# Token loads of the next chunk issued by GpSimd, two groups per transfer, in a fused S4D and gated convolution kernel

## The chip, the cores and the metric

The kernel runs on all 8 cores of one Trainium2 chip. Each core computes one of the 8 batch rows and the cores exchange nothing. The metric is the device time of the slowest core in microseconds (us). The kernel before takes 722.83 us, the median of 3 runs from 722.48 to 724.43.

## The reference

The input x has shape (8, 64, 161, 400): batch, channel C, frequency F, time T. For every batch row and every time step:

```
u  = S4D along the 64 channels, per frequency (a causal convolution of length 64), then GELU
u  = Wout u + bout over the 161 frequencies, GLU:  u[:161] * sigmoid(u[161:])
x1 = u + x
g  = sigmoid(Wg . layernorm(x1; w0, b0) + bg)       # 1x1 convolution over channels
v  = layernorm((Wi . x1 + bi) * g; w1, b1)          # both norms over C and F, per time step
y  = conv of v over frequency, 3 taps, 64 -> 64 channels, + bc
```

Both norms use the sample standard deviation (ddof 1) plus 1e-8.

## The kernel before

**Tiles.** The 400 time steps ("tokens") are cut in 4 chunks of 100 (`TK`). The 161 frequencies form 81 pairs, the pairs form 21 groups (`NG`) of 4 pairs, the last with one. Two layouts are in use: channels of a pair on 128 partitions (`xring`, `parts`, the output ring), and tokens on 100 partitions (`z`, `x1`). x comes from HBM twice: by channels in `xring`, for the S4D convolution, and by tokens into `x1`, for the residual.

**Stages of a chunk.** (1) Mixing: `z` is transposed, multiplied by Wout in float32 split in high and low parts, made into GLU values, and GpSimd adds them to `x1` in place (`add`, L518). (2) Gating: `x1` is transposed back, multiplied by the gate weights and Wi; VectorE writes the gated product over `x1`. (3) Last phase: statistics, then for each group g the normed `x1` is transposed on TensorE (`v_channels`, L894, semaphore `v_transposed`), scaled by VectorE (L1285), rounded to its high part by ScalarE (L685), its low part is made by GpSimd (L544), and TensorE convolves group g - 2 (`conv`, L919). VectorE adds the bias (L1298) into an output ring of 3 groups and SyncE stores it (L373). The norms of even groups are on VectorE (L1273), those of odd groups on ScalarE (L689).

**Work of the next chunk in this one.** The S4D units of chunk j + 1 (`s4d`, L770) are spread over the stages of chunk j: units 0 to 5 early, units 6 to 9 while the statistics of the last phase are made, unit 10 and 11 at g = 1 of the last phase (behind the transposes of groups 0 and 1), units 12 to 20 one per step from g = 10. Their input is a ring `xring` of 7 group slots, loaded in three units of 2, 2 and 3 groups. The load of groups 11 to 13 (600 KB, L360) fills the slots of groups 4 to 6, and so waits until unit 6 has run (`s4d_done`).

**The order of SyncE's queue.** SyncE issues all these DMAs in one written order. In the last phase, for each `step` from 0: the loads of `xring` that are placed at this step (at step 1: groups 11 to 13, 14 and 15, 16 and 17), then the store of group step - 3, then `load_tokens(j + 1, step)`. That function waits until group `step` of `x1` has been transposed for the last time, and overwrites it with the tokens of the next chunk, in two transfers: rows 0 to 95, and rows 96 to 99.

**The order of GpSimd.** For each group: the low part, and behind groups 6, 9 and 12 two gate low parts of the next chunk (`gate_low`, L498). Then the next chunk's mixing: small low parts (`low`, L507), and the 32 `add`s. The first `add` waits for all tokens (`tokens_in`).

Of the kernel before, what the change touches and what calls it, by code (L numbers as in the profile page):

```python
# [12 lines left out]
B, C, F, T = 8, 64, 161, 400  # L13
# [3 lines left out]
TK = T // NCHUNK  # L17
# [5 lines left out]
GP = 4  # L23
NG = -(-PAIRS // GP)
# [6 lines left out]
GSLOTS = 3  # L31
OSLOTS = 3
VSLOTS = 4
TOKEN_PARTS = NG
TOKEN_ROWS = (0, 96, TK)
FIRST_LATE = 11
GATE_AT = (6, 9, 12)
FIRST_GATES = 6
# [64 lines left out]
def conv_seq_program(nc, xc, xt, ssm, packed, w_rest, gate_in, bi_rows, out):  # L103
    ctx = ExitStack()
    with ctx:
# [10 lines left out]
        x1 = sb("x1", [P, 2 * PAIRS, C])  # L116
# [103 lines left out]
        F_EARLY = 2 * GP * FIRST_LATE  # L220
# [39 lines left out]
        tokens_in = sem("tokens_in")  # L260
# [3 lines left out]
        first_tokens_in = sem("first_tokens_in")  # L264
# [29 lines left out]
        v_transposed = sem("v_transposed")  # L294
# [43 lines left out]
        def _(sp):  # L338
# [20 lines left out]
                dst = xring[:, slot:slot + n, :, :].rearrange("p s m t -> p (s m) t")[:, 0:n_pairs, :]  # L359
                sp.dma_start(dst, xc[j, :, GP * g:GP * g + n_pairs, :]).then_inc(x_in[u], 16)  # L360

            def load_tokens(j, g):

                f0, f1 = 2 * GP * g, min(F, 2 * GP * (g + 1))
                sp.wait_ge(v_transposed, NG * (j - 1) + g + 1)
                for r0, r1 in zip(TOKEN_ROWS, TOKEN_ROWS[1:]):
                    sp.dma_start(x1[r0:r1, f0:f1, :], xt[j, r0:r1, f0:f1, :]).then_inc(tokens_in, 16)

            def store(j, g):

                n = pairs_of(g)
# [9 lines left out]
            for r in range(1, XROUNDS):  # L381
                q0 = r * XSLOTS * GP
                n_pairs = min(XSLOTS * GP, PAIRS - q0)
                sp.dma_start(x_first[r][:, 0:n_pairs, :], xc[0, :, q0:q0 + n_pairs, :]).then_inc(first_x_in[r], 16)
            sp.dma_start(x1[0:TK, F_EARLY:F, :], xt[0, :, F_EARLY:F, :]).then_inc(tokens_in, 16)


            def toeplitz(part):
# [24 lines left out]
            for j in range(NCHUNK):  # L413
                more = j + 1 < NCHUNK
                if more:
                    for u in range(len(XUNITS)):
                        load_x(j + 1, 0, u)
                    for u in range(len(XUNITS) - 1):
                        load_x(j + 1, 1, u)
                for step in range(NG + 3):  # L420
                    if more and step == 1:
                        load_x(j + 1, 1, len(XUNITS) - 1)
                    for u, (slot, n) in enumerate(XUNITS):
                        before = XSLOTS + slot + n - 1
                        if more and step == (before - LEAD if before >= EARLY else 1):
                            load_x(j + 1, 2, u)
                    if step >= 3:
                        store(j, step - 3)
                    if more and step < NG:
                        load_tokens(j + 1, step)  # L430

            for s in range(OSLOTS):
                sp.wait_ge(out_stored[s], stored(NCHUNK, 0))
# [2 lines left out]
        def _(pool):  # L436
# [66 lines left out]
            def chunk(j, tail):  # L503
# [6 lines left out]
                def add(s):  # L510

                    if s == 0:
                        pool.wait_ge(tokens_in, 16 * (2 * TOKEN_PARTS * j + 1))
                        if j == 0:
                            pool.wait_ge(first_tokens_in, 16)
                    pool.wait_ge(glu_ready, NSUB * j + s + 1)
                    dst = x1[0:TK, 0:F, 2 * s:2 * s + 2]
                    pool.tensor_tensor(dst, dst, glu[s % 2][0:TK].rearrange("p c f -> p f c"),  # L518
                                       ALU.add).then_inc(residual_added, 1)
# [21 lines left out]
                for g in range(NG):  # L541
                    n = pairs_of(g)
                    pool.wait_ge(v_high_ready, NG * j + g + 1)
                    pool.tensor_tensor(vl[:, g % VSLOTS, 0:n, :], vw[:, g % 2, 0:n, :],  # L544
                                       vh[:, g % VSLOTS, 0:n, :].bitcast(F32), ALU.subtract).then_inc(v_low_ready, 1)
                    if not tail and g in GATE_AT:
                        gate_low(j + 1, GATE_AT.index(g))

# [838 lines left out]
```

## Time and profile before

| | |
|---|---|
| median of 3 runs | 722.83 us |
| the profiled execution | 722.09 us |
| spans of its cores | 712.8 to 720.0 us (cores 4 and 7: 720.0) |
| TensorE busy | 619.9 us, 86% of core 4's span |
| VectorE / ScalarE / GpSimd busy | 475.9 / 437.8 / 430.4 us |
| the DMA engines | 54.92 MB, mean 76 GB/s |
| mean granted TensorE clock | 0.967 to 0.974 |

All rows of the profile in this document are of core 4 where no other core is named. A span runs from a core's first to its last instruction; a core's span and the launch around it make the time, here 722.09 - 720.0 = 2.1 us more than the longest span. Times in a timeline count from the start of the span. "Idle before" in brackets is how long the engine had stood still and what ended it. "PE" is TensorE, "PEld" its weight loads, "DVE" VectorE, "ACT" ScalarE, "POOL" GpSimd, "SPq" the queue of SyncE. L numbers are lines of the kernel.

### The profile page before, as it was taken

The numbers are of one execution on the slowest core, as the hardware profiler recorded it, in microseconds if no ns is written. First come the engines' busy times: TensorE is split into PE (matmuls) and PEld (weight loads), VectorE is DVE, ScalarE is ACT, GpSimd is POOL, SyncE is SP. The second block draws the span as 40 slices with busy tenths as digits, with TensorE's granted clock in tenths as the row PEclk, the third lists the DMA queues.
The fourth block names the chain that finished last, engine by engine and source line by source line (L and its number), as shares of the span: only waits on it lengthen the run. The fifth ranks groups of instructions, "written<-read, shape, count | busy, mean of one in ns | idle before, by whom it ended". The sixth has DMA issues, their size and how long they took to land.

```text
span 719.8 us, 13655 instructions; the slowest of 8 cores (712.8 to 720.0 us)
## 1 busy us (share of the span) xinstructions
PE 617.8 (86%) x4744; PEld 591.0 (82%) x4744; DVE 475.3 (66%) x1010; ACT 438.1 (61%) x972; POOL 430.1 (60%) x484
## 2 busy tenths in 40 slices
PE   1067788999969999999969999999879999799698
PEld 1027688899958999999869899999879999789597
DVE  6992256668836567768746567768745577578766
ACT  2024647578846666678746666678746666288543
POOL 9422089936427579846437489746346499556354
PEclk9999989999989999999989999999999999899889
DMA  7719700010037730010047620000067400000023
GB/s 180 210 39 150 188 21 1 1 47 1 1 125 209 207 110 1 13 36 1 1 150 232 184 83 2 24 24 3 1 201 221 147 1 1 2 1 1 1 98 134
DMA packets 36773, 54.92 MB, mean 76 GB/s; under 512 B 15260, under 2 KB 26166, under 8 KB 36250
## 3 DMA queue, kind: packets, MB, share of 16 engines
q1 hardware_dynamic: 36370, 53.55, 26.3%
q8 instruction: 38, 0.62, 0.4%
q0 software_dynamic: 336, 0.51, 0.4%
q14 instruction: 29, 0.24, 0.1%
HBM read 37.11 MB, written 16.93 MB: 75 GB/s over the span
## 4 chain that ended last, share of the span: by engine, by line
PE 66%; DVE 12%; DMA 8%; POOL 6%; issue 3%; SPq 3%; ACT 2%; DVEq 0%; POOLq 0%
PE ps L919 11%; PE ps L845 6%; PE ps L770 5%; PE ps L846 5%; PE ps L847 5%; POOL x L518 5%; PE ps L807 4%; PE ps L812 4%; PE ps L808 4%; PE ps L809 4%; PE ps L830 4%; PE ps L894 4%; DMA x<-in_xt_dram 3%; PE ps L793 3%; PE ps L856 2%
## 5 line engine op out<-in xcount | busy, mean ns | idle before, releaser
L518 POOL TENSOR_TENSOR x<-x,turn 100x322 f32<-100x322 f32 x128 | 159.1, 1265 | 28.1 <-DVE turn L1200 18.5
L498 POOL TENSOR_TENSOR gates<-G,gates 64x256 fp32r<-64x256 f32 x168 | 119.5, 711 | 85.3 <-ACT gates L596 78.5
L544 POOL TENSOR_TENSOR parts<-turn,parts 128x400 fp32r<-128x400 f32 (+1 forms) x84 | 85.6, 1022 | 87.3 <-ACT parts L685 86.2
L1200 DVE TENSOR_TENSOR turn<-ps,turn 100x322 f32<-100x322 f32 x128 | 63.1, 494 | 71.0 <-ACT turn L605 63.9
L845 PE MATMUL ps<-gates,parts 128*100 128x256 f32 x324 | 96.3, 297 | 3.1 <-DVE parts L1218 1.7
L605 ACT ACTIVATE turn<-ps 100x322 f32<-100x322 f32 x128 | 56.2, 440 | 69.6 <-PE ps L812 69.4
L1285 DVE TENSOR_TENSOR turn<-ps,w1c 128x400 f32<-128x400 f32 (+1 forms) x84 | 46.9, 558 | 75.4 <-PE ps L894 74.4
L846 PE MATMUL ps<-gates,parts 128*100 128x256 f32 x324 | 92.0, 284 | 0.0
L847 PE MATMUL ps<-gates,parts 128*100 128x256 f32 x324 | 91.8, 283 | 0.0
L685 ACT ACTIVATE parts<-turn 128x400 fp32r<-128x400 f32 (+1 forms) x84 | 44.1, 526 | 77.3 <-DVE turn L1285 77.1
L770 PE MATMUL ps<-toep,xring 128*100 128x128 f32 x542 | 71.5, 283 | 22.2 <-DMA xring<-in_xc_dram 15.0
L807 PE MATMUL ps<-Wh,parts 128*100 128x322 f32 x256 | 83.9, 328 | 3.1 <-DVE parts L1190 2.3
L770 PEld LDWEIGHTS ps<-toep,xring 128*100 128x100 f32 x542 | 64.7, 174 | 23.6 <-DMA xring<-in_xc_dram 15.6
L812 PE MATMUL ps<-Wr,parts 101*100 101x322 f32 x256 | 80.3, 314 | 0.0
L808 PE MATMUL ps<-Wl,parts 128*100 128x322 f32 x256 | 80.1, 313 | 0.0
L809 PE MATMUL ps<-Wh,parts 128*100 128x322 f32 x256 | 79.9, 312 | 0.0
L919 PE MATMUL ps<-parts,Wself_h 128*128 128x400 f32 x168 | 66.1, 393 | 6.0 <-DVE turn L1298 5.1
L596 ACT ACTIVATE gates<-G 64x256 fp32r<-64x256 f32 x168 | 67.4, 401 | 2.1
L1258 DVE TENSOR_TENSOR x<-ps,turn 100x512 f32<-100x512 f32 (+1 forms) x84 | 56.2, 668 | 17.0 <-ACT turn L654 7.5
L646 ACT ACTIVATE parts<-ps 128x400 fp32r<-128x400 f32 (+1 forms) x84 | 41.0, 494 | 38.2 <-PE ps L830 38.1
L1182 DVE BATCH_NORM_STATS2 stats<-x 100x6 f32<-100x322 f32 x128 | 62.0, 487 | 2.4 <-POOL x L518 2.4
L654 ACT ACTIVATE turn<-ps,rstd 100x512 f32<-100x512 f32 (+1 forms) x84 | 56.0, 671 | 10.2 <-PE ps L858 8.3
(144 smaller groups left out, 1585.7 us busy)
## 6 DMA issues: line engine op xcount, KB each, us to landing
out_dram<-turn SPq DMA_DIRECT2D x80, 200.0 KB, 2.6
x<-in_xt_dram SPq DMA_DIRECT2D x60, 192.0 KB
xring<-in_xc_dram SPq DMA_DIRECT2D x20, 400.0 KB, 5.0
xring<-in_xc_dram SPq DMA_DIRECT2D x7, 600.0 KB, 5.5
x<-in_xt_dram SPq DMA_DIRECT2D x1, 2200.0 KB
x<-in_xt_dram SPq DMA_DIRECT2D x1, 1825.0 KB
toep<-kdram SPq DMA_DIRECT2D x8, 224.0 KB, 7.9
G<-in_xc_dram SPq DMA_DIRECT2D x1, 1400.0 KB, 13.9
```

Source lines behind the costliest of these rows:

```text
L498: pool.tensor_tensor(gates[r, GL + at:GL + at + n, r], G[r, GP * g:GP * g + n, :], gates[r, GH + at:GH + at + n, r].bitcast(F32), ALU.subt ...
L518: pool.tensor_tensor(dst, dst, glu[s % 2][0:TK].rearrange("p c f -> p f c"), ALU.add).then_inc(residual_added, 1)
L544: pool.tensor_tensor(vl[:, g % VSLOTS, 0:n, :], vw[:, g % 2, 0:n, :], vh[:, g % VSLOTS, 0:n, :].bitcast(F32), ALU.subtract).then_inc(v_low ...
L770: ins = pe.matmul(ps[0:TK, conv_bank(j, g), P * i:P * i + P], x, toep[:, GP * g + i, :], start=True, stop=True)
L807: pe.matmul(o, zh[:, k, l, :], Wh[:, :], start=True, stop=False)
L808: pe.matmul(o, zh[:, k, l, :], Wl[:, :], start=False, stop=False)
L809: pe.matmul(o, zl[:, k, l, :], Wh[:, :], start=False, stop=False)
L812: ins = pe.matmul(o, zrT[0:KR, k, l, :], Wr[:, :], start=False, stop=True)
L845: pe.matmul(o, x1h[:, k % 2, i, :], high, start=(i % 2 == 0), stop=False, skip_group_check=True)
L846: pe.matmul(o, x1h[:, k % 2, i, :], low, start=False, stop=False, skip_group_check=True)
L847: ins = pe.matmul(o, x1l[:, k % 2, i, :], high, start=False, stop=False, skip_group_check=True)
L919: ins = pe.matmul(cols, w[:, :], v.rearrange("p n t -> p (n t)"), start=(m == 0), stop=(m == len(work) - 1), skip_group_check=True)
```

## The change

SyncE's `load_tokens` goes, with its wait for `v_transposed` at every step. GpSimd issues the same loads: behind the low part of every odd group (and of the last, group 20) it waits for `v_transposed` of that group and issues one DMA for the group before and this one, with all 100 rows. That makes 11 DMAs per chunk (ten of two groups, 400 KB, and one of group 20) where there were 42. The semaphore `tokens_in` counts only these; the loads of the first chunk's tokens count on `first_tokens_in`.

```diff
-TOKEN_PARTS = NG
-TOKEN_ROWS = (0, 96, TK)
+TOKEN_PARTS = -(-NG // 2)
@@ SyncE
-            def load_tokens(j, g):
-
-                f0, f1 = 2 * GP * g, min(F, 2 * GP * (g + 1))
-                sp.wait_ge(v_transposed, NG * (j - 1) + g + 1)
-                for r0, r1 in zip(TOKEN_ROWS, TOKEN_ROWS[1:]):
-                    sp.dma_start(x1[r0:r1, f0:f1, :], xt[j, r0:r1, f0:f1, :]).then_inc(tokens_in, 16)
-
@@
-            sp.dma_start(x1[0:TK, F_EARLY:F, :], xt[0, :, F_EARLY:F, :]).then_inc(tokens_in, 16)
+            sp.dma_start(x1[0:TK, F_EARLY:F, :], xt[0, :, F_EARLY:F, :]).then_inc(first_tokens_in, 16)
@@
                     if step >= 3:
                         store(j, step - 3)
-                    if more and step < NG:
-                        load_tokens(j + 1, step)
@@ GpSimd, the first add of a chunk
-                        pool.wait_ge(tokens_in, 16 * (2 * TOKEN_PARTS * j + 1))
-                        if j == 0:
-                            pool.wait_ge(first_tokens_in, 16)
+                        if j:
+                            pool.wait_ge(tokens_in, 16 * TOKEN_PARTS * j)
+                        else:
+                            pool.wait_ge(first_tokens_in, 16 * 2)
@@ GpSimd, last phase, behind the low part of group g
+                    if not tail and (g % 2 or g == NG - 1):
+                        f0, f1 = 2 * GP * (g - g % 2), min(F, 2 * GP * (g + 1))
+                        pool.wait_ge(v_transposed, NG * j + g + 1)
+                        pool.dma_start(x1[0:TK, f0:f1, :], xt[j + 1, :, f0:f1, :]).then_inc(tokens_in, 16)
                     if not tail and g in GATE_AT:
                         gate_low(j + 1, GATE_AT.index(g))
```

## Rows read from the trace of the kernel before

**Rows 1.** The cores: span and mean granted clock.

```profile
core 4: 720.0 us, clock 0.969
core 7: 720.0 us, clock 0.967
```

**Rows 2.** The waits: engine, line, releaser, us in total, times, longest.

```profile
SPq L367 <- PE ps L894: 184.4, 24, 54.3
...
PE ps L770 <- DMA xring<-in_xc_dram: 15.3, 3, 6.2
```

**Rows 3.** Timeline of chunk 1's last phase, its start: start us, us, engine, line.

```profile
355.62 3.71 PE L770 MATMUL ps<-toep,xring 128*100 128x128 f32 x32 [1.13 <-DVE x L1258]
...
360.63 0.70 SPq L367 DMA_DIRECT2D x<-in_xt_dram  x2
...
361.38 1.29 SPq L360 DMA_DIRECT2D xring<-in_xc_dram  x3
...
361.86 2.14 POOL L544 TENSOR_TENSOR parts<-turn,parts 128x400 fp32r<-128x400 f32 x2 [3.23 <-ACT parts L685]
...
366.79 1.92 PE L770 MATMUL ps<-toep,xring 128*100 128x128 f32 x8 [4.97 <-DMA xring<-in_xc_dram]
...
372.45 0.42 PE L919 MATMUL ps<-parts,Wself_h 128*128 128x400 f32 x1
```

**Rows 4.** Stages: us, PE, PEld, DVE, ACT, POOL busy, PE clock, DMA share, GB/s.

```profile
366.70:372.00 5.30, 5.21 (x28) 5.20 (x29) 1.78 (x4) 0.68 (x2) 1.06 (x1) 0.68 0.52 180
372.00:385.00 13.00, 11.64 (x82) 10.91 (x80) 9.99 (x19) 8.53 (x16) 9.80 (x11) 1.00 0.66 195
385.00:404.00 19.00, 19.00 (x151) 18.75 (x151) 10.06 (x20) 12.85 (x25) 10.47 (x12) 1.00 0.73 213
```

**Rows 5.** Core 7: stall and start of the third convolution, chunks 0 and 2.

```profile
208.79 1.89 PE L770 MATMUL ps<-toep,xring 128*100 128x128 f32 x8 [4.81 <-DMA xring<-in_xc_dram]
...
214.45 0.43 PE L919 MATMUL ps<-parts,Wself_h 128*128 128x400 f32 x1
...
527.89 2.03 PE L770 MATMUL ps<-toep,xring 128*100 128x128 f32 x8 [4.21 <-DMA xring<-in_xc_dram]
...
534.45 0.43 PE L919 MATMUL ps<-parts,Wself_h 128*128 128x400 f32 x1
```

**Rows 6.** Time to landing of L360's loads: three at 361.4, two at 462.2.

```profile
DMA to landing us min/median/max: 5.4/6.0/7.1
...
DMA to landing us min/median/max: 3.2/3.3/3.4
```

**Rows 7.** GpSimd's own DMAs during set-up (ns min/median/max), and VectorE's norms.

```profile
L484 POOL DMA_DIRECT2D Rg<-rdram x4: 567/572/589, 62.0 to 63.8; - x4
...
L476 POOL DMA_DIRECT2D rdram<-x x2: 836/1070/1304, 52.6 to 53.9; - x2
...
L1273 DVE TENSOR_SCALAR x<-x,rstd,nmr x44: 304/538/1331, 199.1 to 708.8; 100x512 f32<-100x512 f32 x40, 100x64 f32<-100x64 f32 x4
```

**Rows 8.** GpSimd and TensorE in the middle of chunk 1's last phase.

```profile
380.02 2.23 POOL L544 TENSOR_TENSOR parts<-turn,parts 128x400 fp32r<-128x400 f32 x2
...
381.99 0.42 PE L919 MATMUL ps<-parts,Wself_h 128*128 128x400 f32 x1 [1.02 <-DVE turn L1298]
...
389.77 1.05 POOL L544 TENSOR_TENSOR parts<-turn,parts 128x400 fp32r<-128x400 f32 x1 [1.27 <-ACT parts L685]
```

**Rows 9.** The end of chunk 1 and the start of chunk 2's mixing, in the timeline.

```profile
410.23 0.57 DVE L1298 TENSOR_TENSOR turn<-ps,obias 128x400 f32<-128x400 f32 x1 [2.54 <-DMA out_dram<-turn]
...
410.97 0.57 PE L793 MATMUL ps<-ident,turn 100*101 100x100 f32 x4 [1.06 <-DVE turn L1292]
...
414.69 2.48 POOL L518 TENSOR_TENSOR x<-x,turn 100x322 f32<-100x322 f32 x2 [3.59 <-DVE turn L1200]
```

**Rows 10.** Landing of GpSimd's last set-up DMA (L489, at 64.3), and that stretch.

```profile
DMA to landing us min/median/max: 9.8/9.8/9.8
...
60.00:69.00 9.00, 9.00 (x68) 9.00 (x69) 0.00 (x0) 4.63 (x8) 2.83 (x5) 0.82 0.96 143
```

## Prediction, written before the changed kernel was run

> **What bounds the kernel now.** I read the cores first. Cores 4 and 7 end last together at 720.0 us [rows 1]; both must get faster for the time to fall. Next the waits: TensorE is 86% busy, and its largest single cause of idling inside the chunks is the same in every chunk but the last: S4D matmuls (L770) wait 15.3 us in 3 waits for a load of `xring` [rows 2]. In the same view SyncE's queue stands 184.4 us before `load_tokens` (L367) until a transpose (L894) is done. That is idle queue time, harmless in itself, but everything written behind it in the queue waits too.
>
> The timeline shows that these two belong together [rows 3]. Units 6 to 9 run from 355.62, 32 matmuls in 3.71 us, so unit 6 has run by about 355.62 + 0.93 = 356.6, and from then the slots for groups 11 to 13 are free. The queue, however, stands at step 0 in `load_tokens(0)`. That passes only at 360.63, when group 0 is transposed, and takes 0.70 us for two issues; the load of groups 11 to 13 follows at 361.38. TensorE is ready for unit 11 at 366.79 - 4.97 = 361.8 and gets its data at 366.79. The load comes 4.8 us after its slots are free, and it has 200 KB of tokens ahead of it.
>
> The stall costs more than its length. Behind it the granted clock is 0.68 for 5.3 us [rows 4], so mostly the lower level, 1.2 GHz; before it TensorE had stood still for 5.0 us [rows 3]. From there to the convolution of group 2 takes 372.45 - 366.79 = 5.7 us.
>
> **What the change moves: the load of x.** SyncE's queue no longer stops at step 0. The load of groups 11 to 13 issues when unit 6 is done, at 356.6, and lands alone in the queue. Its time to landing was 5.4 to 7.1 us for the three loads issued together behind tokens, and 3.2 to 3.4 us for two 400 KB loads in a stretch with nothing else in flight [rows 6]. For 600 KB alone I take 3.4 us plus the other 200 KB at about 300 GB/s, 0.7 us: 4.1 us. It lands at 360.7, 1.1 us before TensorE wants it. The bounds are 3.2 us and 7.1 us (landing at 363.7, a stall of 1.9 us).
>
> How long is the way without the stall? Unit 11 takes 0.9 us (8 of the 32 matmuls in 3.71 us), three transposes of a group 0.35 each, two convolutions of six 400-column matmuls at the full clock 1.1 each (both from the steady part of the phase, where TensorE is 19.00 of 19.00 us busy at clock 1.00 [rows 4]): 4.2 us. The low parts of groups 0 and 1 are ready at 362.9 and 364.0 [rows 3]; the convolutions reach them at 363.1 and 364.5, so they hardly bind. Convolution 2 then starts at 361.8 + 4.2 = 366.0 in place of 372.45: 6.4 us.
>
> On core 7 the same subtraction, stalled start minus stall plus 4.2 against its convolution 2 [rows 5]: 214.45 - (208.79 - 4.81 + 4.2) = 6.3 in chunk 0 and 534.45 - (527.89 - 4.21 + 4.2) = 6.6 in chunk 2; the stall of chunk 1 is the same in kind and gives 6.7. Together 19.6 us. Core 4, with its first stall of 6.20 us, gains about 2 more. Core 7 sets the time then. Against the ideal I put 1 us in all for a landing that is a little late.
>
> **What it adds: 11 DMA issues per chunk on GpSimd.** The nearest rows are GpSimd's own DMAs: 0.57 us for each of four of 60 KB, and 0.84 to 1.30 us for stores cut in very many 128-byte pieces [rows 7]. A token DMA is 100 rows of 4 KB each, in number of pieces like the first: I take 0.6 us, between 0.57 and 1.30. The new wait for `v_transposed` costs nothing: the low part before it has used that transpose. Behind the DMA on GpSimd stand the next low part, which a convolution needs, and the gate lows.
> - Groups 10 to 19: low parts have 1.27 us of idle before each [rows 8], two per DMA; 0.6 hides, and even 1.3.
> - Groups 2 to 9: the steps without S4D units are shorter, and two gate lows follow groups 6 and 9. From 372 to 385 GpSimd is busy 9.80 of 13 us [rows 4]; the three DMAs of that stretch take 1.8 of the 3.2 left. Low part 7 ends at 381.1 and its convolution starts at 381.99 [rows 8]: a cover of 0.9 us. If issues were 1.3 us, 0.4 would show for each. VectorE's norms also lengthen when GpSimd is busy back to back (0.54 us alone, 1.33 at most [rows 7]), which held that convolution 1.02 us. I take 0.5 us per chunk, 1.5 in all; bounds 0 and 2 per chunk.
> - End of the phase: DMA (18, 19) stands before low part 20, DMA 20 stands before the first small low parts of mixing. With 0.6 each, some 0.2 us show; 0.5 in all.
>
> **The end of a chunk.** VectorE's bias add of group 19 waits 2.54 us for a store that shares the queue with the tokens, and through it TensorE idles 1.06 us [rows 9]. With the tokens in GpSimd's queue, stores stand behind nothing. Chunks 0 and 2 show less. A gain of 0.3 us per chunk, 1.0 in all; bounds 0 and 2.5, the whole wait in one chunk.
>
> The first `add` starts at 414.69 [rows 9], 1 us earlier in the new order. The last token DMA is issued near 408.4 of the old clock and has 5 us to land, which is what I expect under the stores and 1.4 MB of x. So no cost taken; its bound is in the rivals.
>
> The transfers themselves move the same bytes at a DMA share of 0.73 [rows 4]. The Trainium skill, "DMA: Bandwidth & Descriptors", section "Why a DMA increments its semaphore by 16 and not by 1", says a 100-partition transfer can spread over only 10 of the 16 engines where 96 rows take all 16 (with an exception for GpSimd's). No run here shows it for GpSimd; it would lift the share of ten engines to some 0.88, below full, and leaves the sum as it is.
>
> **Sum.** Core 7's span 720.0 - 19.6 + 1.0 + 1.5 + 0.5 - 1.0 = 702.4 us; with 2.1 us around it 704.5. The profiled 722.09 lies 0.7 below the median, so 705 us.
>
> **The rivals.**
> (a) Each issue takes 1.1 to 1.3 us. For: the 1.30 us row; and VectorE's norms, 10 in a chunk, may hold GpSimd's descriptor work for 0.54 us as the two engines hold each other already (1.33 against 0.54 [rows 7]). Against: four issues of 0.57 back to back. Price per chunk, with issue cost c: 4 (c - 0.9) + (c - 0.6) + c = 6c - 4.2, which is 2.4 to 3.6 us. Less the 2 us already in the sum: 705 + 5 to 9, so 712 us. The Trainium skill, "SBUF — State Buffer", section "Summary: rules for kernel authors", speaks for it: a DMA issued from GpSimd has its descriptors starved while VectorE is in a two-port mode, so issue from ACT or SP.
> (b) The x load lands as late as now after its issue, 5.4 to 7.1 us, because the load itself is slow with all cores loading: stalls of 0.2 to 1.9 us and part of the slow clock, 1.5 us per chunk on average: 709 us. Against: 400 KB in 3.3 us [rows 6].
> (c) The last token DMAs land as late as GpSimd's set-up DMA did, 9.8 us [rows 10]: 408.4 + 9.8 = 418.2, the first `add` starts 3.5 to 4.5 us late. GpSimd has some 2.4 us of idle left in the mixing to catch up: 1 to 2 us per chunk remain, 710 us. Against: that row's stretch has a DMA share of 0.96 [rows 10], the end of a chunk about 0.7.
> (d) Slower than before. GpSimd becomes the bound of the last phase: an issue, with descriptor work and VectorE's holds, takes 2 us or more. It decides where 6c - 4.2 exceeds the 6.2 us gained per chunk, so from c = 1.75 us; at c = 2.5 it costs 10.8 per chunk, 705 - 2 + 32 = 735 us. For: a low part every 1.46 us (convolution plus transposes) leaves GpSimd 0.4 us. Against: no row above 1.30.
> (e) The load isn't early after all, since another wait of the queue stands before it: about 722 us. I find none: the two x loads before it were issued in the gating stage.
>
> **How the numbers follow.** Forecast 0.62 (own range 699 to 709), (a) 0.12, (b) 0.09, (c) 0.07, (d) 0.08, (e) 0.02. The range must leave out no more than 2 in 10: 698 (nothing late, all of the end gained) to 714 holds the forecast and most of (a) to (c). About 0.3% (2 us) is what a measurement can tell from no change. Faster by more: 0.89; within: 0.03; slower: 0.08.
>
> **What would show it.** Right: no wait of L770 for `xring` above 1 us in any of three chunks; SyncE issues L360 some 5 us before the first L894 of the phase has freed group 0; the granted clock stays near 1.00 from there; eleven DMAs per chunk on GpSimd at about 0.6 us; low parts before convolutions with at most small waits; the first `add` released by VectorE, not by a DMA. Wrong: GpSimd's DMAs above 1 us and L919 waiting for L544; or the first `add` released by `in_xt_dram`; or L770 still waiting 2 us and more.

## The result, and the profile after

The changed kernel takes 702.82 us, the median of 4 runs from 702.15 to 705.52, against 723.55 us for the kernel before on the same chip (4 runs, 722.48 to 724.43): a ratio of 0.9721, interval 0.9691 to 0.9752. It is 20.7 us faster. The forecast was 705 us. Run again later beside other kernels it took 704.21 us, ratio 0.9727 (0.9703 to 0.9752). Now and then the cores of one die run at a lower clock, whatever the kernel, and the time is some per cent longer; such executions are left out of every time here.

All rows of after are of core 3, its slowest, where no other core is named. The lines have moved: S4D matmuls L770 are now L765, transposes L894 are L889, convolutions L919 are L914, the bias add L1298 is L1293, the norm L1273 is L1268, the low part L544 is L535, the x load L360 is L359, the store L373 is L365, the `add` L518 is L509. The new DMA is L540.

The cores come first, as in [rows 1]: span and mean granted clock.

```profile
core 3: 700.1 us, clock 0.980
core 6: 691.9 us, clock 0.983
core 7: 697.9 us, clock 0.983
```

Every core is faster, 692 to 700 us where it was 713 to 720, and the mean clock rose by 0.01. Core 7, for which the forecast was added up, took 697.9 us; the longest is now core 3. The waits answer to [rows 2] (engine, line, releaser, us in total, times, longest):

```profile
SPq L359 <- PE ps L765: 348.7, 20, 72.5
SPq L365 <- DVE turn L1293: 240.8, 79, 115.7
...
DVE turn L1293 <- DMA out_dram<-turn: 15.0, 11, 2.5
...
POOL x L509 <- DMA x<-in_xt_dram: 9.0, 1, 9.0
...
PE ps L914 <- POOL parts L535: 2.3, 2, 1.6
```

There is no longer a line that has S4D matmuls wait for a load of `xring`; it was 15.3 us in 3 waits. SyncE's x loads now wait for nothing but their slots, and its stores for nothing but the bias add. The only `add` released by a token load is in chunk 0, whose tokens this change does not touch. TensorE waits 2.3 us in all for low parts on this core and 0.7 us on each of the seven others, as on every core before, so the loads on GpSimd delay it little. One line has grown: VectorE's bias add waits 15.0 us for stores. It was 7.2 us on core 3 before, and over the cores it went from 4.6 to 7.2 us up to 6.6 to 15.0 us.

The start of chunk 1's last phase, in the timeline, answers to [rows 3] (start us, us, engine, line):

```profile
349.81 3.11 PE L765 MATMUL ps<-toep,xring 128*100 128x128 f32 x27
350.33 5.45 SPq L359 DMA_DIRECT2D xring<-in_xc_dram  x3
...
353.66 0.88 PE L889 MATMUL ps<-ident,x 100*128 100x100 f32 x8 [0.74 <-DVE x L1268]
...
354.38 1.91 PE L765 MATMUL ps<-toep,xring 128*100 128x128 f32 x16
...
355.46 2.17 POOL L535 TENSOR_TENSOR parts<-turn,parts 128x400 fp32r<-128x400 f32 x2 [3.23 <-ACT parts L680]
...
357.58 0.58 POOL L540 DMA_DIRECT2D x<-in_xt_dram  x1
...
358.18 1.06 POOL L535 TENSOR_TENSOR parts<-turn,parts 128x400 fp32r<-128x400 f32 x1
...
359.38 0.43 PE L914 MATMUL ps<-parts,Wself_h 128*128 128x400 f32 x1
```

SyncE issues the load of groups 11 to 13 at 350.33, while units 6 to 9 run and 3.3 us before the first transpose at 353.66. When TensorE comes to units 10 and 11 at 354.38, it runs all 16 matmuls in one piece; before, the eight of unit 11 stood 4.97 us. The new DMA at 357.58 lies between two low parts, as written. The load issued at 350.33 landed after (view of L359, window 350.2 to 350.9):

```profile
DMA to landing us min/median/max: 3.8/3.8/3.8
```

It landed at 354.1, 1.2 us before TensorE came to unit 11 at about 355.3. In chunk 2 the same load took 4.1 us.

The stages answer to [rows 4] (us, PE, PEld, DVE, ACT, POOL busy, PE clock, DMA share, GB/s). The first is the start of the phase, the second the steps without S4D units, the third the steady part:

```profile
353.50:359.00 5.50, 5.34 (x44) 5.26 (x45) 4.06 (x9) 4.37 (x9) 3.44 (x4) 1.00 0.56 154
359.00:372.00 13.00, 11.26 (x80) 10.52 (x78) 8.89 (x18) 7.65 (x15) 10.64 (x14) 1.00 0.74 217
372.00:391.00 19.00, 19.00 (x151) 18.75 (x150) 10.14 (x21) 13.35 (x25) 13.61 (x17) 1.00 0.69 211
```

The clock of 0.68 in the start is gone. In the steady part TensorE is 19.00 of 19.00 us busy in both kernels, with 151 matmuls in both, although GpSimd is now 13.61 us busy instead of 10.47. The new DMAs went into idle time of GpSimd there.

The DMAs of GpSimd (ns min/median/max, then times to landing) answer to [rows 7] and [rows 10]:

```profile
L540 POOL DMA_DIRECT2D x<-in_xt_dram x33: 553/570/628, 204.3 to 548.2; - x33
...
DMA to landing us min/median/max: 4.1/4.7/6.2
```

To see where the 20.7 us came from, I cut every trace into stages. The last phase of a chunk is counted from its first transpose to the first `add` of the next chunk. Within it, the bias adds of the groups mark the progress. These are medians over the 8 cores in us from the first transpose, worked out from the timelines:

| chunk, kernel | group 0 | 2 | 4 | 10 | 16 | next `add` |
|---|---|---|---|---|---|---|
| 0, before | 11.3 | 14.3 | 17.9 | 30.9 | 44.6 | 53.8 |
| 0, after | 5.0 | 8.0 | 12.7 | 24.6 | 38.3 | 47.4 |
| 1, before | 11.4 | 14.4 | 18.0 | 31.0 | 44.7 | 54.7 |
| 1, after | 5.0 | 8.0 | 13.0 | 24.6 | 38.3 | 47.6 |
| 2, before | 11.5 | 14.5 | 18.1 | 31.2 | 44.8 | 53.1 |
| 2, after | 5.0 | 8.0 | 12.7 | 24.7 | 38.3 | 47.0 |

The mean of the three phases over all cores fell from 53.8 to 47.6 us, so 6.3 us per chunk and 18.9 us in three (from unrounded values). All of it is there at group 0. The change then loses 1.1 to 1.4 us up to group 4, has it back by group 10, and the end is about as long as before: from group 16 to the `add` 9.2, 10.0 and 8.3 us before, 9.1, 9.3 and 8.7 us after. By means over the cores instead of medians it is 9.0 us before and 9.1 after.

The mean span fell from 717.1 to 696.4 us, by 20.7. The other 1.8 us are in stages that the change does not touch, above all the last chunk's mixing and gating (106.2 to 105.2) and what follows it (40.8 to 40.2). In the second run of the same kernel these two are 106.0 and 40.7, so I don't count them to the change (medians over the cores).

### The profile page after: what moved, and what is told of

Read it like the earlier page. It is cut to its first block, busy times and chain, and to the rows that moved or that the text cites. A ratio compares the mean times of both kernels' runs of the same rounds, so it can differ in the third digit from the quotient of the medians.

```text
span 700.1 us, 13562 instructions; the slowest of 8 cores (691.9 to 700.1 us)
## 1 busy us (share of the span) xinstructions
PE 612.4 (87%) x4744; PEld 585.1 (84%) x4744; DVE 474.3 (68%) x1010; ACT 438.2 (63%) x972; POOL 446.6 (64%) x517
## 4 chain that ended last, share of the span: by engine, by line
PE 67%; DVE 12%; DMA 7%; POOL 6%; issue 3%; SPq 2%; ACT 2%; DVEq 0%; POOLq 0%
PE ps L914 10%; PE ps L840 6%; PE ps L841 5%; PE ps L842 5%; PE ps L765 5%; PE ps L802 5%; PE ps L807 4%; PE ps L803 4%; PE ps L804 4%; POOL x L509 4%; PE ps L825 4%; DMA out_dram<-turn 4%; PE ps L889 3%; DMA x<-in_xt_dram 3%; PE ps L788 3%
## 5 line engine op out<-in xcount | busy, mean ns | idle before, releaser
L509 POOL TENSOR_TENSOR x<-x,turn 100x322 f32<-100x322 f32 x128 | 159.1, 1265 | 28.0 <-DVE turn L1195 18.1
L535 POOL TENSOR_TENSOR parts<-turn,parts 128x400 fp32r<-128x400 f32 (+1 forms) x84 | 85.3, 1018 | 52.5 <-ACT parts L680 50.8
L1280 DVE TENSOR_TENSOR turn<-ps,w1c 128x400 f32<-128x400 f32 (+1 forms) x84 | 46.9, 559 | 50.5 <-PE ps L889 49.1
L765 PE MATMUL ps<-toep,xring 128*100 128x128 f32 x542 | 68.6, 278 | 6.4 <-DVE x L1253 3.4
L914 PE MATMUL ps<-parts,Wself_h 128*128 128x400 f32 x168 | 64.6, 385 | 9.6 <-DVE turn L1293 6.8
L765 PEld LDWEIGHTS ps<-toep,xring 128*100 128x100 f32 x542 | 62.7, 170 | 7.2 <-issue 3.7
```

The source lines that it names most:

```text
L765: ins = pe.matmul(ps[0:TK, conv_bank(j, g), P * i:P * i + P], x, toep[:, GP * g + i, :], start=True, stop=True)
L914: ins = pe.matmul(cols, w[:, :], v.rearrange("p n t -> p (n t)"), start=(m == 0), stop=(m == len(work) - 1), skip_group_check=True)
```

## The experiments

Each was compared with the kernel before on its own chip; a ratio is to that kernel. "Phase" is the length defined above, mean over 8 cores and three chunks. It is 53.8 us before and 47.6 us after, also when the changed kernel was run again. "Store" is the median time of an output store from issue to landing, from the last section of the page of the profile, which is that of one core. The comparisons ran on several chips, so ratios compare better than times.

| kernel | time, us | ratio (interval) | phase | store |
|---|---|---|---|---|
| before | 723.55 | 1 | 53.8 | 2.6 |
| after | 702.82 | 0.9721 (0.9691 to 0.9752) | 47.6 | 3.7 |
| after, again | 704.21 | 0.9727 (0.9703 to 0.9752) | 47.6 | 3.7 |
| x_first | 701.75 | 0.9719 (0.9683 to 0.9754) | 47.0 | 2.6 |
| held | 718.08 | 0.9923 (0.9898 to 0.9948) | 51.6 | 3.7 |
| rows96 | 704.92 | 0.9760 (0.9728 to 0.9792) | 47.6 | 3.6 |
| no_tokens | 698.64 (one) | | 46.5 | 2.0 |
| per_group | 712.60 | 0.9852 (0.9826 to 0.9877) | 49.6 | 3.6 |
| sp_pairs | 706.70 | 0.9770 (0.9750 to 0.9790) | 48.1 | 2.8 |
| pool_busy | 721.93 | 0.9965 (0.9945 to 0.9985) | 52.8 | 4.0 |
| tail_after | 701.71 | 0.9703 (0.9674 to 0.9731) | 46.9 | 2.9 |
| tail_after, again | 701.41 | 0.9686 (0.9662 to 0.9710) | 47.0 | 2.6 |
| act_pairs | 711.56 | 0.9841 (0.9810 to 0.9871) | 49.4 | 4.3 |
| group_late | 719.33 | 0.9929 (0.9902 to 0.9956) | 51.9 | 3.0 |

**x_first: the x load alone is moved.** The kernel before, with all tokens left on SyncE, and one line changed:

```diff
-                    if more and step == 1:
+                    if more and step == 0:
                         load_x(j + 1, 1, len(XUNITS) - 1)
```

> The kernel before with one line moved: SyncE issues the load of groups 11 to 13 of the next chunk at step 0, ahead of the token loads of group 0, instead of at step 1. The tokens stay with SyncE, two transfers per group. Theory 1 (the order of SyncE's queue alone): the x load issues when unit 6 is done, the three stalls of L770 for xring go, and the time is that of the changed kernel or some us below it, since the stores keep their landing of 2.6 us: 698 to 704 us. Theory 2 (it is the tokens leaving SyncE's queue that helps, by fewer transfers or by the second queue): the stalls stay above 2 us each and the time is 712 to 722.

It took 701.75 us, ratio 0.9719. Its SyncE queue on core 7, at the start of chunk 0's last phase:

```profile
196.39 0.33 SPq L360 DMA_DIRECT2D xring<-in_xc_dram  x1
200.28 0.74 SPq L367 DMA_DIRECT2D x<-in_xt_dram  x2
```

The x load goes out 3.9 us ahead of the first token load instead of behind it. No matmul waits for `xring` any more. This one line gives the whole gain of the change. The phase is even 0.6 us shorter than after, and stores land in 2.6 us as before. GpSimd's part in the change is thus not what made it faster.

**held: the change, with the old wait put back.** The tokens stay on GpSimd, but SyncE waits at step 0 for the transposes of group 0, as its token load did:

```diff
                 for step in range(NG + 3):
+                    if more and step == 0:
+                        sp.wait_ge(v_transposed, NG * j + 1)
```

> The changed kernel, but SyncE waits at step 0 until group 0 is transposed, as it did before; GpSimd issues the tokens as in the change. Theory 1: the x load issues late again (about 4.8 us after unit 6), though with no tokens ahead of it; it lands in 4.1 to 5 us, stalls of 3.5 to 4 us and a slow clock behind them come back: 716 to 722 us. Theory 2: the tokens are out of the queue, so the gain stays: 702 to 706.

It took 718.08 us, 15.3 more than the changed kernel, as expected of theory 1. On core 3 the stall is back (timeline):

```profile
200.85 2.30 SPq L359 DMA_DIRECT2D xring<-in_xc_dram  x3
...
206.23 2.03 PE L767 MATMUL ps<-toep,xring 128*100 128x128 f32 x8 [4.19 <-DMA xring<-in_xc_dram]
```

The wait alone, with no token load behind it, brings back 4.0 of 6.3 us per chunk. The stalls are shorter here: the three sum to 10.8 us on core 3 against 15.0 before. The x load no longer has 200 KB of tokens and their 0.7 us of issue ahead of it, which is the likely reason. That is 1.4 of the missing 2.3 us per chunk. The cost is not the same in each chunk: the phases are 52.1, 52.8 and 49.5 us.

**no_tokens: the floor.** The loads of the next chunks' tokens are left out; chunks 1 to 3 so work on the values that chunk 0 left in `x1`.

```diff
-                    if not tail and (g % 2 or g == NG - 1):
-                        f0, f1 = 2 * GP * (g - g % 2), min(F, 2 * GP * (g + 1))
-                        pool.wait_ge(v_transposed, NG * j + g + 1)
-                        pool.dma_start(x1[0:TK, f0:f1, :], xt[j + 1, :, f0:f1, :]).then_inc(tokens_in, 16)
```

> The changed kernel without the token loads of chunks 1 to 3 and without the wait for them: the output of these chunks is computed from stale tokens. It shows what all token traffic and its issues cost: stores should land in 2 us or less, no wait of VectorE for them, no DMA issues on GpSimd. I expect 695 to 699 us by either theory; 702 would say that the stores and the issues cost nothing.

It took 698.64 us, with a longest span of 696.8. This is a single time, so it has no interval. The phase is 46.5 us: that is 1.1 us shorter than after and 0.5 us shorter than x_first. So the 12.4 MB of tokens cost the changed kernel some 3 us in three chunks, and x_first 1.5 us. In the middle, group 4's bias add is at 11.6 us in no_tokens and x_first, and at 12.7 in after.

**rows96 and per_group: the form of the transfers.** First each DMA of GpSimd was cut into rows 0 to 95 and rows 96 to 99, as SyncE's had been. Second, one DMA of 100 rows for every group, behind its low part (21 per chunk).

```diff
 rows96
-                        pool.dma_start(x1[0:TK, f0:f1, :], xt[j + 1, :, f0:f1, :]).then_inc(tokens_in, 16)
+                        for r0, r1 in ((0, 96), (96, TK)):
+                            pool.dma_start(x1[r0:r1, f0:f1, :], xt[j + 1, r0:r1, f0:f1, :]).then_inc(tokens_in, 16)
 per_group
-                    if not tail and (g % 2 or g == NG - 1):
-                        f0, f1 = 2 * GP * (g - g % 2), min(F, 2 * GP * (g + 1))
+                    if not tail:
+                        f0, f1 = 2 * GP * g, min(F, 2 * GP * (g + 1))
```

> The changed kernel with each of GpSimd's token loads cut in rows 0 to 95 and 96 to 99, so 22 issues per chunk instead of 11. In the changed kernel the stores land in 3.6 us (median) where before they took 2.6, and VectorE waits longer for the output ring. Theory E (100 rows spread over fewer engines, which the stores share): landing back to about 2.7 us, VectorE's wait for stores back to 6 us, about 700 us, less what 11 more issues of 0.57 us cost. Theory B (bursts of 400 KB, or the second queue taking turns): landing stays near 3.6 us and the time is 703 to 706.

> The changed kernel, but GpSimd issues one DMA of 200 KB behind the low part of every group (21 per chunk) instead of one of 400 KB behind every second. Cutting off 4 of the 100 rows left the landing of the stores at 3.6 us, against 2.6 in the kernel before, so it is one of two. Theory B1 (the burst of 400 KB that a store meets): landing falls to about 2.7 us and VectorE's waits for stores to 6 us or less; 702 to 704 us. Theory B2 (the second queue, which takes turns with SyncE's): landing stays at 3.4 us or more; 704 to 707 us, with ten more issues of 0.57 us.

rows96 took 704.92 us, with stores at 3.6 us and the phase at 47.6: neither moved, although 11 more DMAs stand on GpSimd in each chunk. That the stores land late beside GpSimd's loads is therefore not due to their 100 rows loading some DMA engines more than others. per_group has half the bytes in each transfer, and stores still at 3.6 us, so it is not the size of one transfer either. But its 712.60 us are above both expectations, it is 2.1 us longer per chunk, and the bias adds of chunk 0 say where: group 0 comes at 6.7 us instead of 5.0, and 1.7 us stays up to group 2; at the end it is 45.9 (group 20) and 50.1 (next `add`) against 43.0 and 47.4. The timeline of core 3, chunk 0, shows where the 1.7 us arise:

```profile
202.43 1.04 POOL L535 TENSOR_TENSOR parts<-turn,parts 128x400 fp32r<-128x400 f32 x1 [3.23 <-ACT parts L680]
...
203.42 0.64 POOL L540 DMA_DIRECT2D x<-in_xt_dram  x1
...
204.08 1.06 POOL L535 TENSOR_TENSOR parts<-turn,parts 128x400 fp32r<-128x400 f32 x1
...
204.14 2.84 DVE L1268 TENSOR_SCALAR x<-x,rstd,nmr 100x512 f32<-100x512 f32 x1
...
205.06 0.55 POOL L540 DMA_DIRECT2D x<-in_xt_dram  x1
...
205.62 1.06 POOL L535 TENSOR_TENSOR parts<-turn,parts 128x400 fp32r<-128x400 f32 x1
...
207.38 0.56 DVE L1293 TENSOR_TENSOR turn<-ps,obias 128x400 f32<-128x400 f32 x1
```

A DMA of 0.64 us now stands between low parts 0 and 1, and GpSimd runs from 202.43 to 206.68 without a gap. VectorE's norm at 204.14, in itself 0.54 us, is recorded with 2.84 us, and ends only behind the low part that ends at 206.68. The first bias add is queued behind it and starts at 207.38. The DMA's 0.64 us alone would not explain the 1.7 us.

The same kernel also has phases without this hold. In chunk 2 of cores 0, 4 and 5 the norm started 0.1 to 0.3 us later, counted from the first transpose. Core 4:

```profile
515.22 0.59 POOL L540 DMA_DIRECT2D x<-in_xt_dram  x1
...
515.83 1.06 POOL L535 TENSOR_TENSOR parts<-turn,parts 128x400 fp32r<-128x400 f32 x1
...
516.03 1.16 DVE L1268 TENSOR_SCALAR x<-x,rstd,nmr 100x512 f32<-100x512 f32 x1
...
516.81 0.55 POOL L540 DMA_DIRECT2D x<-in_xt_dram  x1
```

GpSimd runs the same chain, but the norm ends at 517.19, behind the first low part and while the DMA is being issued. It took 0.90 to 1.16 us on these three cores, and group 0's bias add comes at 5.2 us instead of 6.7. Group 1's comes at 7.8 instead of 8.7, against 7.0 in after. So the long hold costs 1.5 us at group 0 and 0.9 us from group 1 on; the rest of the lag goes with the two issues between the first low parts.

**group_late: only that DMA moved away.** per_group, with group 0's load issued together with group 1's, behind low part 1.

```diff
-                    if not tail:
-                        f0, f1 = 2 * GP * g, min(F, 2 * GP * (g + 1))
+                    for q in ([] if tail or g == 0 else [0, 1] if g == 1 else [g]):
+                        f0, f1 = 2 * GP * q, min(F, 2 * GP * (q + 1))
```

> per_group (one 200 KB load of GpSimd per group, 712.6 us) with the load of group 0 issued behind the low part of group 1, together with that of group 1. In per_group the first bias add of the last phase comes 1.7 us later than in the changed kernel (6.7 against 5.0 us from the first transpose) and the lag is never made up. If that is the issue between low parts 0 and 1, which the first convolutions wait for, this kernel is back at 5.0 us and at 704 to 707 us. If it is the number of issues, it stays at 710 or more.

The start was repaired: group 0 at 5.0 us. But the time was 719.33 us, 7 us more than per_group. Neither theory explains that: 704 to 707 us was expected with the start repaired, and the number of issues is that of per_group. The same hold had moved one group on: group 1 is at 9.5 us, where it is at 7.0 in after, and group 10 at 28.1 instead of 24.6. Core 7's timeline, chunk 0:

```profile
207.54 0.55 POOL L540 DMA_DIRECT2D x<-in_xt_dram  x1
...
208.10 1.05 POOL L535 TENSOR_TENSOR parts<-turn,parts 128x400 fp32r<-128x400 f32 x1
...
208.20 2.79 DVE L1268 TENSOR_SCALAR x<-x,rstd,nmr 100x512 f32<-100x512 f32 x1
...
209.10 0.54 POOL L540 DMA_DIRECT2D x<-in_xt_dram  x1
209.66 1.04 POOL L535 TENSOR_TENSOR parts<-turn,parts 128x400 fp32r<-128x400 f32 x1
...
210.91 0.56 DVE L1293 TENSOR_TENSOR turn<-ps,obias 128x400 f32<-128x400 f32 x1
...
211.62 0.67 PE L914 MATMUL ps<-parts,Wself_h 128*128 128x400 f32 x1 [2.25 <-DVE turn L1293]
...
212.09 0.54 PE L914 MATMUL ps<-parts,Wprev_h 128*128 128x400 f32 x1
```

GpSimd runs DMA, low part, DMA, low part without a gap. VectorE's norm, of 0.54 us, starts at 208.20 and ends at 210.99, when the second low part is over at 210.70. The bias add queued behind it is late, TensorE stands still 2.25 us, and behind this its matmuls take 0.67 and 0.54 us where they took 0.34, at a mean granted clock of 0.72 from 211 to 217 us (1.00 in the 3 us ahead of the stall). per_group's stall at this place is 1.2 us (core 3) and has no slow clock behind it (1.00 from 208 to 214 us); of the 2.3 us per chunk between the two kernels, 2.0 are there at group 10. It is no accident of one core. The norms on core 7, ns min/median/max:

```profile
L1268 DVE TENSOR_SCALAR x<-x,rstd,nmr x44: 304/542/2790, 200.7 to 704.1; 100x512 f32<-100x512 f32 x40, 100x64 f32<-100x64 f32 x4
```

The longest norm is 2.79 to 2.81 us on each of the 8 cores of group_late and 2.83 to 2.84 on each of per_group, and a norm of that length (2.78 us and more) stands in all 24 last phases with tokens of group_late and in 21 of 24 of per_group. In after the longest is 0.75 to 1.59 us over the cores, in rows96 1.03 to 1.43, in pool_busy, where memsets follow each DMA, 1.21 to 1.23. The Trainium skill, "SBUF — State Buffer", section "Who interferes with whom", says that VectorE in a two-port mode, which `tensor_scalar` can enter, and GpSimd contend for one pair of ports, and that whoever issues first keeps it for its whole instruction while the other fully blocks. The trace agrees that the norm blocks; in these 45 places it was held past the end of GpSimd's instruction, through an issue and a second low part. This isn't so wherever GpSimd runs without a gap. All kernels together have 306 other norms that start during a low part which an issue and another low part follow at once. All of them end 0.3 to 0.5 us behind the first low part, while the issue is running, so the issue as such does not hold the norm. The 45 have two things in common: a DMA issue stands directly ahead of the low part, and the norm starts 0.06 to 0.13 us behind the low part's start. On the three cores above it started 0.2 us behind it or later. In eight places with the same start, but arithmetic of GpSimd ahead instead of an issue, the norm was not held. Why these two matter, no run shows.

**pool_busy: the issue cost raised to 1.8 us.** The formula of rival (a) was put to the test. Behind each DMA of the changed kernel stand two memsets of an unused tile, 0.63 us each:

```diff
                         pool.dma_start(x1[0:TK, f0:f1, :], xt[j + 1, :, f0:f1, :]).then_inc(tokens_in, 16)
+                        for n in range(2):
+                            step(pool.memset(idle[:, :], 0.0))
```

> The changed kernel with two memsets of about 0.55 us each behind every one of GpSimd's token DMAs, on a tile of their own: the price of one issue becomes about 1.8 us instead of 0.57. The prediction's formula, 6 c - 4.2 us per chunk with c the cost of one issue, gives 6.6 us per chunk, nearly 20 us in all: 718 to 723 us, with convolutions (L914's successor) waiting for low parts. If GpSimd has more room than the formula says, under 712 us.

It took 721.93 us, nearly the time before and within the 718 to 723 us expected. The waits (as above) and a piece of core 5's timeline show GpSimd as the bound:

```profile
PE ps L918 <- POOL parts L537: 15.5, 25, 1.1
```

```profile
367.51 0.57 POOL L542 DMA_DIRECT2D x<-in_xt_dram  x1
...
368.07 1.26 POOL L544 MEMSET idle<- 128x592 f32 x2
...
369.41 2.04 POOL L537 TENSOR_TENSOR parts<-turn,parts 128x400 fp32r<-128x400 f32 x2
...
370.51 0.45 PE L918 MATMUL ps<-parts,Wself_h 128*128 128x400 f32 x1 [0.34 <-POOL parts L537]
```

With c = 0.57 + 1.26 = 1.83 us the formula gives 6 x 1.83 - 4.2 = 6.8 us per chunk; the phase grew by 5.2 us (52.8 against 47.6). So the cover is about what the forecast took it for, with some 1.6 us more of it, and at 0.57 us an issue is inside it.

**sp_pairs and act_pairs: who issues.** sp_pairs is x_first with SyncE loading two groups at a time, behind every odd step. act_pairs is the changed kernel with ScalarE issuing the same DMAs, behind the high part of odd groups, and nothing new on GpSimd.

```diff
 sp_pairs
-                    if more and step < NG:
+                    if more and step < NG and (step % 2 or step == NG - 1):
                         load_tokens(j + 1, step)
 act_pairs
                     act.activation(vh[:, g % VSLOTS, 0:n, :], vw[:, g % 2, 0:n, :], ACT.Copy).then_inc(v_high_ready, 1)
+                    if early and (g % 2 or g == NG - 1):
+                        f0, f1 = 2 * GP * (g - g % 2), min(F, 2 * GP * (g + 1))
+                        act.wait_ge(v_transposed, NG * j + g + 1)
+                        act.dma_start(x1[0:TK, f0:f1, :], xt[j + 1, :, f0:f1, :]).then_inc(tokens_in, 16)
```

> x_first (the kernel before with the x load moved ahead) with SyncE's token loads in pairs of groups, rows 0 to 95 and 96 to 99: 400 KB bursts in SyncE's own queue. Theory B1: stores land in 3.3 us or more although there is no second queue, and the time is 703 to 706 us. Theory B2: landing 2.7 us or less, 701 to 704 us.

> The changed kernel with the same 400 KB token loads, all 100 rows, issued by ScalarE behind its high part of every odd group instead of by GpSimd. Stores land in 3.6 us with GpSimd's loads, whether these are of 400 KB, of 200 KB or cut at row 96, and in 2.6 to 2.8 with SyncE's, of 200 or 400 KB. Theory Q (any second queue takes turns with the stores): landing stays at 3.4 us or more. Theory S (it is GpSimd's kind of queue): landing 2.9 us or less. The time: 701 to 704 us if ScalarE has room for 11 issues per chunk; a ScalarE issue of 1 us or more before a high part would show as convolutions waiting and 705 or more.

sp_pairs: 706.70 us, more than either theory gave, stores at 2.8 us. The pairs as such leave the stores nearly alone, and cost 1.1 us per chunk against loads per group. act_pairs: 711.56 us, also above both expectations. An issue takes ScalarE 0.29 us, and GpSimd has no part in it, yet the stores land in 4.3 us and VectorE waits 21.5 us for them. The page of act_pairs has it twice (group of instructions: busy, mean ns, idle before and releaser; DMA issues: KB each, us to landing):

```profile
L1293 DVE TENSOR_TENSOR turn<-ps,obias 128x400 f32<-128x400 f32 (+1 forms) x84 | 46.4, 553 | 24.3 <-DMA out_dram<-turn 21.5
...
out_dram<-turn SPq DMA_DIRECT2D x80, 200.0 KB, 4.3
x<-in_xt_dram ACTq DMA_DIRECT2D x30, 400.0 KB
```

The same place of the page after:

```profile
out_dram<-turn SPq DMA_DIRECT2D x80, 200.0 KB, 3.7
x<-in_xt_dram POOLq DMA_DIRECT2D x30, 400.0 KB, 4.7
```

Both kernels lose at the end of the phase: from group 16 to the next `add` act_pairs takes 10.7 us and sp_pairs 9.8, against 9.1 in after and 8.7 in x_first (means). The stores are slow where the tokens come from another engine's queue, GpSimd's or ScalarE's: 2.6 to 2.9 us in the kernels that have all of these loads in SyncE's queue, 3.6 to 4.3 us in those that have the tokens in another. Only group_late, at 3.0 us and with the longest phase but those of before and pool_busy, falls between. One rival is left for act_pairs: rows96 cut the 100 rows for GpSimd's loads only, and no run cut ScalarE's, so how much of the 4.3 us is due to their 100 rows is not known.

**tail_after: the last token loads behind the stores.** x_first, and the token loads of the last four groups (17 to 20) stand behind the stores of groups 17 and 18, so that no store of the phase's end has to follow them:

```diff
-                    if more and step < NG:
-                        load_tokens(j + 1, step)
+                    for g in range(NG):
+                        if more and step == (g if g < NG - 4 else NG - 1 + (g - (NG - 4)) // 2):
+                            load_tokens(j + 1, g)
```

> x_first with the token loads of groups 17 to 20 issued by SyncE behind the stores of groups 17 and 18 (two at each), instead of behind those of 14 to 17. At the end of a chunk VectorE waits some 2 us for the stores of groups 16 and 17, and through it TensorE some 1 us. If the tokens ahead of these stores make that wait, it falls below 1 us and the time to 700 or 701 us; if the tokens then land late for the first add of the next chunk, that wait shows as DMA x<-in_xt_dram in chunks 1 to 3 and the time is 703 or more.

701.71 us in the first comparison. In the last comparison it stood beside the changed kernel on one chip:

> The changed kernel itself, beside the others on the same chip: 702 to 704 us, stores landing in 3.6 us.

> The version with all loads on SyncE, x load first, tokens of groups 17 to 20 behind the stores of 17 and 18, once more beside the changed kernel: it measured 701.7 us against 702.8, with intervals that overlap. Its last phase was 0.6 us shorter per chunk, mean over all cores, so I expect it 1 to 2 us below the changed kernel, and possibly no difference that can be told.

701.41 us (699.18 to 702.59, 6 runs) against 704.21 us (702.47 to 705.55, 6 runs). The medians differ by 2.8 us and the two lists overlap in one value of each, but the intervals of the ratios, 0.9662 to 0.9710 and 0.9703 to 0.9752, still touch. It has the lowest median of the complete kernels and needs no engine for its loads but SyncE; its phase is 47.0 us, equal to that of x_first. The moved tail itself gives nothing over x_first that the runs can tell (701.41 and 701.71 against 701.75): VectorE's waits for stores behind group 16 fell (chunk 0: from 1.1 us to 0.4 and 0.2, means over the cores), but from group 16 to the next `add` it takes 8.7 us in both. That wait was not what bounded the end.

## Why the prediction was right, point by point, and where a step missed

**The cause and its size: right.** The forecast took 6.3, 6.7 and 6.6 us for the chunks, 19.6 us in all, from the stall and the slow clock behind it. At group 0 the traces show 6.3, 6.4 and 6.5 us, 19.2 in all. Undoing the cause alone (held) takes back most of it, and removing it alone (x_first) gives all of it. That a stall of 4.2 to 5 us costs 6.3 us came from measuring the stalled and the free path to the same convolution ([rows 3, 5]). The free path was forecast as 4.2 us from TensorE's readiness for unit 11 to the third convolution. After, unit 11 starts half of 1.91 us behind 354.38, at 355.3, and the third convolution at 359.38 (last row of the timeline of after above): 4.0 us.

**A late landing, +1.0 us: missed.** The x load landed in time in all three chunks; no wait for `xring` is left. The landing itself was forecast well, 4.1 us against 3.8 and 4.1 measured, and 1.1 us early against 1.2; the term stood on top of this as a margin, without a row of its own, and was 1.0 too much. Rival (b) fell with it.

**The cost of an issue: right.** The DMA was taken as 0.6 us, within 0.57 to 1.30; it is 0.57 (0.55 to 0.63). Rival (a)'s price was borne out in size by pool_busy (5.2 us per chunk where its formula gives 6.8); its condition was not met, as the longest of the 33 DMAs took 0.63 us of GpSimd. The rule of the Trainium skill, "SBUF — State Buffer", section "Summary: rules for kernel authors", that spoke for it did not show in these times. What did show was the hold the other way round: GpSimd's instructions kept VectorE's norm out (per_group, group_late), which the forecast weighed only as the 1.33 us of [rows 7].

**The middle, +1.5 us: missed, and for another reason than put.** From group 0 to 10 the phase took 19.6 us before and 19.6 after, so 0. In between there is a lag of 1.1 to 1.4 us at group 4, but it is not GpSimd's. The timeline of chunk 1:

```profile
367.13 0.57 DVE L1293 TENSOR_TENSOR turn<-ps,obias 128x400 f32<-128x400 f32 x1 [1.81 <-DMA out_dram<-turn]
...
367.85 0.42 PE L914 MATMUL ps<-parts,Wself_h 128*128 128x400 f32 x1 [1.42 <-DVE turn L1293]
```

VectorE waits for a store whose slot of the output ring it wants. The lag is made up by group 10, so the stretch behind has slack. In x_first, with faster stores, there is no lag. The step named the right part of the phase as tight and the wrong engine.

**The end, a gain of 1.0 us, "stores stand behind nothing": the step that failed.** The forecast had the stores land sooner once the tokens were in another queue. They land later, 3.7 us against 2.6. At the end of chunk 1, core 3, VectorE still waits for stores (start us, us, line, idle before):

```profile
394.95 0.57 DVE L1293 TENSOR_TENSOR turn<-ps,obias 128x400 f32<-128x400 f32 x1 [1.14 <-DMA out_dram<-turn]
...
398.44 0.26 DVE L1293 TENSOR_TENSOR turn<-ps,obias 128x100 f32<-128x100 f32 x1 [2.05 <-DMA out_dram<-turn]
```

The wait of 2.54 us that core 4 had before [rows 9] has not gone: its largest part now stands before the bias add of the last group, at 398.44, and TensorE's next matmuls of mixing wait 1.28 us for VectorE behind it. Over the cores, the end from group 16 to the `add` is shorter by 0.1, 0.7 and -0.4 us by medians, 0.4 in all, and no shorter by means. The mistake was to read one wait of a queue's order (a store that stands behind a token load) as one that goes away when the load leaves the queue. The bytes are the same and still in flight together. That leaving the queue took away the order among them as well is a likely reading, which no run separates from others. The Trainium skill, "DMA: Bandwidth & Descriptors", section "Issuing engines are not separate DMA queues", says that DMAs from different engines interleave on the same 16 engines, so a second issuer saves only issue time. The runs agree in that the second issuer brought no gain over x_first, and show a price on top: after and act_pairs, both with a second queue, have stores 1.1 and 1.7 us later than x_first.

**The end of GpSimd, +0.5 us: could not be seen apart.** The end as measured holds it too. The last DMA of chunk 1 was issued at 395.12, and the first `add` at 401.88 was released by VectorE, not by a load; rival (c) fell.

**Rival (d), slower than before,** did not come. Its price needed 1.75 us for an issue, and it was 0.57. pool_busy at 1.83 us (ratio 0.9965) shows that such an issue would have taken the gain. group_late with 21 issues (ratio 0.9929) lost three quarters of the 2.8% in another way, the reverse of the one in (d): GpSimd held a norm of VectorE, once per chunk, and TensorE's stall and slow clock followed.

**The sum.** Forecast were 19.6 - 1.0 - 1.5 - 0.5 + 1.0 = 17.6 us. The phases gave 18.9 us by their means. The start term was 0.4 us too large against the 19.2 at group 0; the other terms summed to a loss of 2.0 where the traces have 0.3. Core 7's span fell by 22.1 us, to 697.9 where the sum had 702.4, while the longest span of all cores fell by 19.9, from 720.0 to 700.1. That the forecast of 705 came within 2.2 us of the median is in part luck: the misses in the middle (1.5 us too much lost) and at the end (1.0 us gained that wasn't) have opposite signs, and the slowest core was not the one of the sum.

**What stays open.** Why a second queue slows the stores. For GpSimd's loads the experiments exclude the 100 rows (rows96) and the size of a transfer (per_group, and sp_pairs for SyncE's). act_pairs shows that it also happens without GpSimd, but its 100 rows were not tested. Whether the DMA engines switch between queues in a way that holds the smaller transfer, or whether in one queue a store is simply ahead of a load issued later, no run here separates.

## What to carry to other kernels

When an engine's queue waits, look at what is written behind the waiting instruction, and try to move that one first: here a load whose slots were free stood behind another load's wait, and one line moved in the written order gave the same 20 us as a new issuer. Moving loads to another engine's queue does not make the rest of the traffic faster; measure the stores that feed back into the pipeline (2.6 to 3.7 us here). Where GpSimd issues DMAs between its own arithmetic, put them where it has idle time on both sides, in few large ones, and look at VectorE's longest instruction as well as at GpSimd's.

## What the runs showed of the hardware that was not expected

- A VectorE `tensor_scalar` of 0.54 us was recorded with 2.78 to 2.84 us in 45 places, on every core of group_late and per_group, where it started 0.06 to 0.13 us behind the start of a low part that had a DMA issue directly ahead and an issue and a low part behind. Started 0.2 us behind or later in the same chain, it took 0.90 to 1.16 us (three cores of per_group). In rows96, with two DMAs in a row behind every second low part, the longest norm was 1.43 us.
- With loads of 400 KB in a second queue, 200 KB stores in the first landed in 3.7 us (loads issued by GpSimd) or 4.3 us (by ScalarE) instead of 2.6 us.
- A DMA of 100 x 4 KB rows costs GpSimd 0.57 us and ScalarE 0.29 us of their time. Cutting GpSimd's into 96 and 4 rows changed neither the time (704.92 us) nor the stores' landing (3.6 us).
